# Split float32r products for the attention projections of an adaptive-norm block

### What is the reference?

```python
h = _layernorm(x) * (1 + ca) + sa
x_ = rms(h, g_pre); xc = rms(x_, g_chunk_norm)
k = (xc @ w_k.T)            # 256 -> 4 heads x 128
v = (xc @ w_v.T)            # 256 -> 4 heads x 128
landmarks = xc.mean(chunk) @ w_lmk.T
qr = rms(rms(x_, g_pre_retr) @ w_q_retr.T, g_q_retr)   # 256 -> 32
q = (x_ @ w_q.T)            # 256 -> 16 heads x 128
...                         # retrieval weights rw, attention p within chunks
out = (p @ v) @ w_o.T       # 2048 -> 256
x = x + ga * (h + out)
h2 = _layernorm(x) * (1 + cb) + sb
x = x + gb * (routed experts(h2) + shared expert(h2))
```

### What was edited?

The weights w_q, w_k, w_v, w_retr, w_lmk, w_o, the normalised input of the projections (hcur) and the attention output (ao) are each kept as a float32r high part and a float32r low part (the f32 value less the high part). Each product of f32 operands becomes three float32r products: high by high, high by low, low by high. The parts are made by ScalarE, VectorE and GpSimd; in a round GpSimd takes the new hcur in three steps in place of one, and VectorE subtracts the high part of ao from the PSUM bank, upon which the output projection and the next transposes now wait. The memory of the raw and split query, key and value weights is used again by the expert part, so the first expert weights are loaded after the last value projection. The three-product form (`split`) is the one that the expert part uses.

```diff
-        w_q, w_kv, w_o = sb("w_q", [P, KF, H * HD]), sb("w_kv", [P, KF, NKV]), sb("w_o", [P, H, D])
+            wq_raw, wkv_raw = sb("wq_raw", [P, KF, H * HD], F32, early), sb("wkv_raw", [P, KF, NKV], F32, early)
+            wq_lo, wkv_lo = sb("wq_lo", [P, KF, H * HD], F32R, early), sb("wkv_lo", [P, KF, NKV], F32R, early)
+            wq_hi, wkv_hi = sb("wq_hi", [P, KF, H * HD], F32R, early), sb("wkv_hi", [P, KF, NKV], F32R, early)
...
+        wo_lo, wo_hi = sb("wo_lo", [P, H, D], F32R), sb("wo_hi", [P, H, D], F32R)
...
 (sync)
+            sp.wait_ge(*pe_v.at(B - 1, "V1"))
             for j in range(2):
                 sp.dma_start(w_raw[:, j, :, :], wffn[j, :, :, :]).then_inc(ld_w[j], 16)
...
 (gpsimd)
                 pool.wait_ge(*pe_v.at(b, "V1", o - 1))
-                pool.tensor_copy(hcur[:, :, :], hT[:, :, bass.ds(b + o, 1), :].rearrange("p k o l -> p k (o l)")).then_inc(*g_h.does("h"))
+                pool.wait_ge(*v_kv.at(b, "kss1", o - 1))
+                h = hT[:, :, bass.ds(b + o, 1), :].rearrange("p k o l -> p k (o l)")
+                h_now = squares[:, :].rearrange("p (k l) -> p k l", k=KF)
+                pool.tensor_copy(h_now, h).then_inc(*g_h.does("take"))
+                pool.tensor_copy(hcur_hi[:, :, :], h).then_inc(*g_h.does("hi"))
+                pool.wait_ge(*g_h.at(b, "hi", o - 1))
+                pool.tensor_tensor(hcur_lo[:, :, :], h_now, hcur_hi[:, :, :].bitcast(F32), ALU.subtract).then_inc(*g_h.does("lo"))
...
+            def weights_low(lo, raw, hi):
+                return pool.tensor_tensor(lo, raw, hi.bitcast(F32), ALU.subtract)
...
+            for n in range(4):
+                pool.wait_ge(wo_high, n + 1)
+                heads = slice(n * G, (n + 1) * G)
+                weights_low(wo_lo[:, heads, :], wo_raw[:, heads, :], wo_hi[:, heads, :]).then_inc(wo_low, 1)
...
 (vector, start part)
+            for k in range(KF):
+                weights_low(k, *KR_PARTS[0][0:2], wkv_lo, wkv_raw, wkv_hi, gain(0, k)).then_inc(wk_low, 1)
             dve.wait_ge(ld_q0, 16)
-            dve.tensor_scalar(w_q[:, 0, :], w_q[:, 0, :], gd[:, 0, 0:1], None, ALU.mult).then_inc(wq_scaled_v, 1)
+            dve.tensor_scalar(wq_hi[:, 0, 0:WQH], wq_raw[:, 0, 0:WQH], gd[:, 0, 0:1], None, ALU.mult).then_inc(wq_high_v, 1)
+            dve.wait_ge(wq_high_v, 1)
+            weights_low(0, 0, WQH, wq_lo, wq_raw, wq_hi, gd[:, 0, 0:1]).then_inc(wq_low_v, 1)
...
 (vector, rounds: called after weights(b, 1) to (b, 4) with u = 0 to 3)
+            def outputs_low(b, u):
+                dve.wait_ge(*pe_o.at(b * HKV, "o", u - 2))
+                for n, (bk, i0, i1) in enumerate(((R0, 3, 7), (R1, 0, 3))):
+                    dve.wait_ge(*a_ao.at(b * HKV, str(n), u))
+                    shape = "p i h q -> p (i h q)"
+                    step(v_ao, b * HKV, u, str(n), dve.tensor_tensor(
+                        ao_lo[:, u % 2, i0:i1, :, :].rearrange(shape), ps[:, bk, 0:(i1 - i0) * P],
+                        ao_hi[:, u % 2, i0:i1, :, :].rearrange(shape).bitcast(F32), ALU.subtract), wait=False)
...
 (tensor)
             def project_kv(name, b, o, t, n0):
                 bk = take(name, b, o)
-                product(bk, [(hcur[:, k, t * P:(t + 1) * P], w_kv[:, k, n0:n0 + KVW]) for k in range(KF)])\
+                tok_ = slice(t * P, (t + 1) * P)
+                product(bk, [x_ for k in range(KF) for x_ in split(hcur_hi[:, k, tok_], hcur_lo[:, k, tok_],
+                                                                  wkv_hi[:, k, n0:n0 + KVW], wkv_lo[:, k, n0:n0 + KVW])])\
...
-                    ins = product(bk[:, hh * TQ:(hh + 1) * TQ], [(w_q[:, k, h * HD:(h + 1) * HD], hcur[:, k, S:L]) for k in range(KF)])
+                    hd = slice(h * HD, (h + 1) * HD)
+                    ins = product(bk[:, hh * TQ:(hh + 1) * TQ], [x_ for k in range(KF) for x_ in split(
+                        wq_hi[:, k, hd], wq_lo[:, k, hd], hcur_hi[:, k, S:L], hcur_lo[:, k, S:L])])
...
-                        (R0, {0: 4, 1: 5, 2: 6, 3: 7}, 0, (a_ao, "0")), (R2, {1: 5, 2: 6, 3: 7, 0: 2}, P, (a_pt, "1")),
-                        (R1, {0: 1, 1: 3}, 0, (a_ao, "1")))):
+                        (R0, {0: 4, 1: 5, 2: 6, 3: 7}, 0, (v_ao, "0")), (R2, {1: 5, 2: 6, 3: 7, 0: 2}, P, (a_pt, "1")),
+                        (R1, {0: 1, 1: 3}, 0, (v_ao, "1")))):
...
             def project(b, u):
-                pe.wait_ge(*a_ao.at(b * HKV, "1", u))
+                pe.wait_ge(*v_ao.at(b * HKV, "1", u))
...
-                        ins = product(ps[:, OB, f * TQ:(f + 1) * TQ], [(w_o[:, h, f * P:(f + 1) * P], ao[:, u % 2, :, hh, :])],
+                        cols = slice(f * P, (f + 1) * P)
+                        ins = product(ps[:, OB, f * TQ:(f + 1) * TQ], split(wo_hi[:, h, cols], wo_lo[:, h, cols],
+                                                                            ao_hi[:, u % 2, :, hh, :], ao_lo[:, u % 2, :, hh, :]),
```

More of the change, by code:

```diff
@@ L110, in build @@
         ones = sb("ones", [P, 1])
-        pick = sb("pick", [P, 4, P])
         chunk_mean = sb("chunk_mean", [P, NT, C])
@@ L114, in build @@
         causal = sb("causal", [P, NI, C])
-        w_q, w_kv, w_o = sb("w_q", [P, KF, H * HD]), sb("w_kv", [P, KF, NKV]), sb("w_o", [P, H, D])
+        with ExitStack() as early:
+            wq_raw, wkv_raw = sb("wq_raw", [P, KF, H * HD], F32, early), sb("wkv_raw", [P, KF, NKV], F32, early)
+        with ExitStack() as early:
+            wq_lo, wkv_lo = sb("wq_lo", [P, KF, H * HD], F32R, early), sb("wkv_lo", [P, KF, NKV], F32R, early)
+            wq_hi, wkv_hi = sb("wq_hi", [P, KF, H * HD], F32R, early), sb("wkv_hi", [P, KF, NKV], F32R, early)
+        NW = 7
+        w_raw = sb("w_raw", [P, 2, NW, P])
+        w_hi, w_lo = sb("w_hi", [P, 3, NW, P], F32R), sb("w_lo", [P, 3, NW - 1, P], F32R)
+        f_g_hi, f_g_lo = sb("f_g_hi", [P, 2, HALF], F32R), sb("f_g_lo", [P, 2, HALF], F32R)
+        f_th, f_a, f_g = (sb(n, [P, 2, HALF]) for n in ("f_th", "f_a", "f_g"))
+        w_pad = sb("w_pad", [P, 2 * KF * (H * HD + NKV) - (2 + 3) * NW * P - 3 * (NW - 1) * P - 10 * HALF])
+        with ExitStack() as early:
+            wo_raw = sb("wo_raw", [P, H, D], F32, early)
+        wo_lo, wo_hi = sb("wo_lo", [P, H, D], F32R), sb("wo_hi", [P, H, D], F32R)
         gd = sb("gd", [P, 3, KF])
@@ L138, in build @@
         tscale, epsT, qeps = sb("tscale", [P, B, NT]), sb("epsT", [P, B, NT]), sb("qeps", [P, B, C])
-        hcur, squares = sb("hcur", [P, KF, L]), sb("squares", [P, KF * L])
+        hcur_hi, hcur_lo = sb("hcur_hi", [P, KF, L], F32R), sb("hcur_lo", [P, KF, L], F32R)
+        squares = sb("squares", [P, KF * L])
         stok = sb("stok", [P, NT])
@@ L156, in build @@
         nw1, nw2 = sb("nw1", [P, HKV * NI]), sb("nw2", [P, HKV * NI])
+        with ExitStack() as early:
+            pick = sb("pick", [P, 4, P], F32, early)
         x2cur, tail = sb("x2cur", [P, KF, L]), sb("tail", [P, KF * L])
@@ L168, in build @@
         d_sc = sb("d_sc", [P, 2, COLS])
[L170 to L177, removed]
         with ExitStack() as early:
             wmod_sb = sb("wmod_sb", [P, KF, 6 * D], F32, early)
-        f_th, f_a, f_g = (sb(n, [P, 2, HALF]) for n in ("f_th", "f_a", "f_g"))
+        pt = sb("pt", [P, 11, P])
+        ao_hi, ao_lo = sb("ao_hi", [P, 2, NI, G, S], F32R), sb("ao_lo", [P, 2, NI, G, S], F32R)
         f_out = xn[:, :, :].rearrange("p (k b) d -> p k b d", k=KF)
@@ L192, in build @@
             sem(n) for n in ("pool_const", "gains_ready", "silu_steps", "mod_product", "mod_steps", "bank_init", "xn_steps"))
-        wk_scaled, wv_scaled, wq_scaled_a, wq_scaled_v = (sem(n) for n in ("wk_scaled", "wv_scaled", "wq_scaled_a", "wq_scaled_v"))
+        wk_high, wk_low, wr_low, wv_high, wv_low, wo_high, wo_low = (
+            sem(n) for n in ("wk_high", "wk_low", "wr_low", "wv_high", "wv_low", "wo_high", "wo_low"))
+        wq_scaled, wv_scaled, wq_high_a, wq_high_v, wq_low_v, wq_low_p = (
+            sem(n) for n in ("wq_scaled", "wv_scaled", "wq_high_a", "wq_high_v", "wq_low_v", "wq_low_p"))
         hT_prod, h_ready, h0_taken, hsq_ready, base_ready, stat_prod, rows_prod, s_steps = (
@@ L222, in build @@
         a_gate = steps("a_gate", ["tanh"])
-        g_h = steps("g_h", ["h"])
+        g_h = steps("g_h", ["take", "hi", "lo"])
         g_kn = steps("g_kn", ["0", "1"])
@@ L236, in build @@
         a_ao = steps("a_ao", ["0", "1"])
+        v_ao = steps("v_ao", ["0", "1"])
         g_pr = steps("g_pr", ["p"], 2)
@@ L276, in _ @@
             for w, n0, n in ((wk, 0, KVW), (wr, 2 * KVW, RD), (wl, 2 * KVW + RD, RD)):
-                sp.dma_start(w_kv[:, :, n0:n0 + n], w.rearrange("(k p) n -> p k n", p=P)).then_inc(ld_k, 16)
+                sp.dma_start(wkv_raw[:, :, n0:n0 + n], w.rearrange("(k p) n -> p k n", p=P)).then_inc(ld_k, 16)
             sp.dma_start(xn[:, NT:B * NT, :], x[1:B, :, :].rearrange("b (t p) d -> p (b t) d", p=P)).then_inc(ld_x, 16)
             for k in range(KF):
```

(104 more changed lines are left out.)

### Where does the old version spend its time?

The page is one execution under the profiler, slowest core; times in us unless marked ns, Lnnn a source line. Parts: engine busy times, 40 slices in busy tenths (PEclk is TensorE's granted clock), DMA queues, the critical chain, the costliest instruction groups (busy, mean ns, idle before and its releaser), DMA issues.

```text
span 430.4 us, 7053 instructions
## 1 busy us (share of the span) xinstructions
PE 404.8 (94%) x2186; PEld 339.5 (79%) x2186; DVE 263.1 (61%) x752; ACT 175.4 (41%) x378; POOL 76.2 (18%) x113
## 2 busy tenths in 40 slices
PE   7988999999999999999999999988789999999994
PEld 7777976798977798978788987877567888888883
DVE  4668169472376876256777164991777666666666
ACT  3432425645255445343465345453113333333331
POOL 5010101131111041110132104132011121132111
PEclk9999699999999999999999999999899999999999
DMA  7970000000000000000000002000101011111202
GB/s 231 408 284 2 1 2 1 2 1 2 0 2 2 0 2 2 0 3 2 0 1 0 0 1 70 18 0 0 45 0 43 0 60 69 43 43 51 78 0 97
DMA packets 8812, 16.80 MB, mean 39 GB/s; under 512 B 1872, under 2 KB 4944, under 8 KB 8528
## 3 DMA queue, kind: packets, MB, share of 16 engines
q1 hardware_dynamic: 8784, 16.47, 11.0%
HBM read 15.42 MB, written 1.05 MB: 38 GB/s over the span
## 4 chain that ended last, share of the span: by engine, by line
PE 74%; DVE 16%; ACT 4%; issue 4%; POOL 1%; DVEq 0%; ACTq 0%; POOLq 0%
PE banks L1043 69%; PE banks L1189 3%; PE banks L1096 2%; DVE smax L826 1%; DVE f_g_lo L1006 1%; DVE f_g L1002 1%; DVE f_a L1000 1%; DVE f_a L997 1%; DVE tail L880 1%; DVE nw L626 1%; DVE nw L627 1%; ACT f_g_hi L576 1%; ACT squares L453 1%; DVE kss L766 1%; DVE tail L873 1%
## 5 line engine op out<-in xcount | busy, mean ns | idle before, releaser
L1043 PE MATMUL banks<-hcur,w_q 128*128 128x224 f32 x256 | 55.2, 367 | 1.0 <-DVE tail L880 0.7
L1043 PE MATMUL banks<-ao,w_o 128*128 128x224 f32 x256 | 51.2, 353 | 0.6 <-ACT ao L502 0.6
L1043 PEld LDWEIGHTS banks<-hcur,w_q 128*128 128x128 f32 x256 | 47.9, 195 | 2.4 <-DVE tail L880 1.0
L1043 PEld LDWEIGHTS banks<-ao,w_o 128*128 128x128 f32 x256 | 47.4, 190 | 2.6 <-issue 1.4
L306 POOL TENSOR_TENSOR d_sc<-d_sc,wpair 128x512 f32<-128x512 f32 x16 | 22.7, 1421 | 135.4 <-DVE wpair L841 135.4
L489 ACT ACTIVATE d_sc<-d_sc,rnq 128x224 f32<-128x224 f32 (+6 forms) x112 | 34.6, 396 | 22.0 <-DVE d_sc L828 11.2
L408 POOL TENSOR_TENSOR w_lo<-w_raw,w_hi 128x768 fp32r<-128x768 f32 x14 | 25.7, 1841 | 99.0 <-ACT w_hi L564 99.0
L576 ACT ACTIVATE f_g_hi<-f_g 128x512 fp32r<-128x512 f32 x26 | 16.4, 631 | 63.0 <-DVE f_g L1002 63.0
L1043 PE MATMUL banks<-f_x_hi,w_hi 128*128 128x512 f32 x104 | 41.3, 397 | 0.2 <-DVE f_a L997 0.2
L1043 PE MATMUL banks<-f_x_hi,w_lo 128*128 128x512 f32 x104 | 41.2, 396 | 0.0
L1043 PE MATMUL banks<-f_x_lo,w_hi 128*128 128x512 f32 x104 | 41.1, 395 | 0.0
(11 more groups left out here) (192 smaller groups left out, 674.7 us busy)
## 6 DMA issues: line engine op xcount, KB each, us to landing
w_raw<-wffn SPq DMA_DIRECT2D x14, 448.0 KB, 3.3
w_q<-wq SPq DMA_DIRECT2D x2, 1024.0 KB, 9.6
w_o<-wo SPq DMA_DIRECT2D x1, 2048.0 KB, 20.1
wmod_sb<-wmod SPq DMA_DIRECT2D x1, 1024.0 KB, 13.8
x2T<-xT SPq DMA_DIRECT2D x1, 1024.0 KB, 15.3
out<-xn SPq DMA_DIRECT2D x4, 256.0 KB, 2.0
xn<-x SPq DMA_DIRECT2D x1, 768.0 KB, 6.7
wmod_sb<-wmod SPq DMA_DIRECT2D x1, 512.0 KB, 4.1
```

The lines of the kernel that those rows point to most:

```text
L1043: ins = pe.matmul(out_, w, m, start=start and n == 0, stop=stop and n == len(pairs) - 1, skip_group_check=True)
```

### What were the times without the change?

| | us |
|---|---|
| median of 3 runs | 433.82 |
| lowest, highest | 433.59, 435.06 |
| the profiled execution, its own time | 432.47 |
| span of the profiled execution | 430.4 |
| TensorE matmul busy | 404.8 (94%) |
| VectorE busy | 263.1 (61%) |
| ScalarE busy | 175.4 (41%) |
| GpSimd busy | 76.2 (18%) |

### What happened to the run time?

Run time went up by 3.0%.

With the change the kernel takes 447.13 us (median of 4 runs, 446.86 to 454.26) against 434.44 us before (433.59 to 435.99): ratio 1.0305, 95% interval 1.0248 to 1.0362. The change makes the kernel 3% slower. The ratio and its interval compare runs in the faster state, without the one of 454.26 us. The profiled execution took 446.86 us with a span of 444.1 us, 13.7 us more than the 430.4 us of before.

A forecast was written before the change was run, and what follows sets the result against it. TensorE's instruction pace was taken to bound the four rounds: 16 - 4.6 - 4 - 4 - 2 = 1.4 us saved at the load floor, some 8 if lower; 6 was taken, giving 428 us, range 418 to 438.

The forecast's parts named there:

- The products' pace sets the gain: In the four repeated rounds TensorE hardly pauses, so its own instruction pace sets the end; about 16 us saved there.
- the floor of a weight load: Eight-column TensorE records still take 0.12 us each, so three 224-column float32r products were put at 0.36 us against 0.40 us.
- Its second fear: 224-column products: float32r no faster than f32, 256 products each 0.8 us dearer, some 640 us; chance one in ten.
- Its 10.8 us for these products: 224-column products: three float32r at the load floor take 0.04 us less than one f32, 256 times.
- the 16 us summed: TensorE alone: 7.0 us from 512-column and 10.8 us from 224-column products, less 1.9 us for retrieval products.
- Its 25 us for a lower floor: TensorE alone saves up to 25 us if the load does not hold the 224-column products.
- the losses that it counted: Taken off TensorE's saving: 4.6 us in two tail rounds, 4 last round, 4 start, 2 first expert weight.
- 2.3 us lost to VectorE: Each of two rounds with a tail: VectorE's added PSUM subtractions make it the pace from scores to first queries.
- The start pays 4 us: Start: GpSimd's subtractions, 1.84 us per 768 columns, and VectorE's add an estimated 4 us.
- The last round pays 4 us: Last round, with a tail: VectorE's added subtractions for each of four groups lose 4 us.
- the late load of the expert weights: Expert part: ScalarE's first expert weight waits for a load issued after the last value projection, 2 us.
- The strongest way to slower: New waits at the start, in the last round and at the first expert weight are twice the count: about 437 us.

### Why was the prediction wrong?

It forecast 428 us; the kernel took 447.13 us, 12.7 us more than before instead of 6 us less.

**The main cause.** The part ahead of the first round, which loads and prepares the weights and projects batch 0, grew by 15.6 us (67.3 to 82.9 us). In it TensorE ran for about 37 us at half clock (1.2 GHz) against 7 us before, and it waited longer for the parts. The shares were taken apart on the chip, by one trace each. Without the making of the weights' low parts the start ends at 76.2 us: 6.7 us are theirs. With batch 0 also projected by f32 products, and the rounds still split, it ends at 70.8 us with 14 us at half clock instead of 32, and the whole kernel takes 433.98 us, level with the kernel before (ratio 0.998, 0.993 to 1.004); with split products on the same waits it had taken 445.28 us. The f32 products are slower at full clock (0.40 us against 0.33 us) and still bring 5.4 us of the start back, so the price is the half clock and not the products' own time. The last 3.5 us of the 15.6 were not taken apart: 14 us at half clock remained where before had 7, and TensorE waited 0.7 us more for the first input's low part.

Runs of one and the same kernel give a second measure of that price. The kernel before spanned 428.8 us at a granted clock of 0.990 and 435.1 us at 0.970; the changed kernel with its pauses filled, 439.1 us at 0.976 and 444.7 us at 0.957; the one with f32 products in the start, 428.5 us at 0.987 and 434.5 us at 0.971. That is 2.9 to 3.8 us for each 1% of the clock. The profiled runs before and after were granted 0.986 and 0.950, so by this estimate 10 to 14 us go with the clock, most of the 13.7 us. The estimate is rough, as longer waits can lengthen a run and go with a lower clock at once.

Why split products bring the clock down stays open. Pauses of TensorE alone do not explain it: with the weights' low parts left out it was busy 15.96 of 16 us from 46 to 62 us, at a granted clock of 0.50. The Trainium skill ("TensorE: Matmul & The Clock Gate", section "What's actually happening") says that a gate sets the clock by how busy TensorE has recently been. The traces agree as to two levels; that stretch does not fit it if busy is taken as the profile counts it.

Point by point:

- *The products' pace sets the gain.* Right in kind. The prediction took 0.12 us for a 224-column float32r product, as the floor of a weight load; it measured 0.11 us. Its second fear, that float32r runs no faster than f32 at 224 columns, fell with that number. Its 10.8 us for these products do not follow from its rows, though: 0.40 us less three times 0.12 us, 256 times, is 8 to 10 us. At the measured 0.11 us it is 17 us, and with the 512-column products (6.5 us less) and the retrieval ones (1.8 us more) some 21 us in all at full clock, by this estimate 5.4 us a batch, against the 16 us summed. Its 25 us for a lower floor would leave 10.4 us after the losses that it counted, not 8.
- *A middle round, with the next batch's projections and the end of the batch before, keeps 1.6 us* (a quarter of the 16 us less 2.3 us lost to VectorE). Measured: 3.2 us for two, so 1.6 each. That is luck: the saving was nearer 5.4 us and the loss nearer 3.8 us. The first round, where no loss was counted, kept 3.4 us and not 5.4. The output projection's split brought nothing on top of the others' in the middle rounds, though by the same estimate its own products save some 2 us in each. What took them is not shown; VectorE's subtraction, on which that projection waits, is the likely cause.
- *The start pays 4 us.* This is the step that failed. It counted the subtractions as instructions and left out what they do to others. GpSimd's held up VectorE's small steps (0.17 us became up to 1.2 us), the making of the parts lay ahead of the first queries (21.6 us became 27.3 us), and no term stood for the clock, though the page before already had a slice at 0.6 in just this part. Measured: 15.6 us.
- *The last round pays 4 us and the late load of the expert weights 2 us.* Too much: the last round lost 2.3 us, some 1.9 us of it to the output projection's split, as it took 39.5 us with that projection left in f32. The late load cost nothing that shows: TensorE's wait ahead of the expert part is 0.99 us before and after, and for VectorE.
- *The expert part was not in the sum.* It lost 2.4 us, since its tiles lie elsewhere. The kernel before with only its tiles moved shows the same pace (4.42 us a turn against 4.31 us).
- *The sum and the number taken.* The sum at the floor was 1.4 us saved, and 6 us was taken between that and 8; the range, 418 to 438 us, had no room for a start that loses nearly four times its 4 us.
- *The strongest way to slower, 437 us by longer waits at the start, in the last round and at the first expert weight,* named the right place but stopped at waits; the clock that falls with them was missing.

### What carries over to other kernels?

A faster form of product brought its saving here only where TensorE stayed at full clock: in the steady rounds. In a start with pauses it cost more than it saved. So try such a form stretch by stretch, and read the granted clock of each before counting. No kernel tried here beat the one before; the best was level with it, and that one left out the making of the weights' low parts. Price a one-time preparation by the chain it stands in and by the engine that it blocks, not by its instructions. When a change moves tiles, compare the pace of parts whose code did not change.

### What did the runs show of the hardware that was not expected?

- Half clock almost without pauses: with the weights' low parts left out, TensorE was busy 15.96 of 16 us from 46 to 62 us at a granted clock of 0.50, with split products of 224 columns, 64-column sums and small transposes.
- The kernel before is near the edge itself: on one chip, spans of 429.3 us at a granted clock of 0.996, 430.2 at 0.986, 436.9 at 0.966 and 441.4 at 0.959. About 1% less of the clock goes with some 3 us of span.
- A VectorE step on 128x6 elements took 0.17 us, and up to 1.19 us while GpSimd subtracted.
- The place of tiles in on-chip memory changed the spacing of 512-column float32r products from 0.227 us (4.31 / 19) to 0.233 us (4.42 / 19), with the same instructions.
- Float32r products of 64 and of 224 columns both followed each other every 0.11 us at full clock.
